# Probability evictions split between ScalarE and VectorE, the end of both roundings moved to GpSimd

## The edit

Quarters 0 and 1 of the probabilities are still copied out by ScalarE and counted by `s_pte`; quarters 2 and 3 are copied by VectorE behind `low_keys` and counted by the new `s_ptd`. The second half of both roundings, the subtraction of MAGIC, is issued on GpSimd; `s_xr` and `s_gr` count the first halves and `s_xq` and `s_gq` now count the second. The intermediate `gr` has two buffers in another part of `y_flat`.

```diff
--- before.py
+++ after.py
@@ -198,11 +198,11 @@
 
         s_kt, s_kte, s_klo, s_sc, s_max, s_nb, s_exp = sems("kt kte klo sc max nb exp")
 
-        s_pt, s_pte, s_pv, s_o, s_ot, s_ote = sems("pt pte pv o ot ote")
-
-        s_ao, s_aoe, s_xq, s_xt, s_xte = sems("ao aoe xq xt xte")
-
-        s_h, s_gelu, s_gq, s_gt, s_gte, s_f, s_fin = sems("h gelu gq gt gte f fin")
+        s_pt, s_pte, s_ptd, s_pv, s_o, s_ot, s_ote = sems("pt pte ptd pv o ot ote")
+
+        s_ao, s_aoe, s_xr, s_xq, s_xt, s_xte = sems("ao aoe xr xq xt xte")
+
+        s_h, s_gelu, s_gr, s_gq, s_gt, s_gte, s_f, s_fin = sems("h gelu gr gq gt gte f fin")
         s_out = [sem("s_out0"), sem("s_out1")]
 
         bank = ctx.enter_context(nc.psum_tensor("bank", [P, 8, 512], F32))
@@ -317,7 +317,7 @@
         o_out = y_flat[:, 13568:14080].rearrange("p (s n) -> p s n", s=2)
         ao_sb = y_flat[:, 14080:14592].rearrange("p (s n) -> p s n", s=2)
         hid = y_flat[:, 8192:10240].rearrange("p (s n) -> p s n", s=2)
-        gr = y_flat[:, 10240:11264]
+        gr = y_flat[:, 4096:6144].rearrange("p (s n) -> p s n", s=2)
 
         w1 = kv_new[:].rearrange("p b n -> p (b n)")
         w2 = w2_in[:]
@@ -575,6 +575,16 @@
             pool.wait_ge(s_old, 16 * B)
             for n in range(B):
                 written(n)
+
+            for n in range(B + 2):
+                if 0 <= n - 1 < B:
+                    pool.wait_ge(s_xr, n)
+                    nc.gpsimd.tensor_scalar(xq[:, n - 1, :], xr[:, (n - 1) % 2, :], MAGIC, None, ALU.subtract).then_inc(s_xq, 1)
+                if 0 <= n - 2 < B:
+                    pool.wait_ge(s_gr, n - 1)
+                    if n >= 4:
+                        pool.wait_ge(s_gt, n - 3)
+                    nc.gpsimd.tensor_scalar(gq[:, n % 2, :], gr[:, n % 2, :], MAGIC, None, ALU.subtract).then_inc(s_gq, 1)
 
         @block.scalar
         def _(act):
@@ -723,9 +733,9 @@
                 w = 2 * P if n < 2 else 4 * P
                 nc.scalar.copy(kq_hi[:, n % 2, 0:w], bank[:, 0, 0:w]).then_inc(s_kte, 1)
 
-            def probabilities_out(n, q0, q1):
-
-                for q in range(q0, q1):
+            def probabilities_out(n):
+
+                for q in range(2):
                     act.wait_ge(s_pt, 4 * n + q + 1)
                     if n >= 2:
                         act.wait_ge(s_pv, n - 1)
@@ -748,19 +758,17 @@
                         act.wait_ge(s_ao, n - 2)
                     nc.scalar.copy(oT[:, 1 - s, :, :].rearrange("p k n -> p (k n)"), bank[:, 0, 0:DM]).then_inc(s_ote, 1)
                 if n < B:
-                    probabilities_out(n, 0, 2)
+                    probabilities_out(n)
                 if n + 2 < B:
                     keys_out(n + 2)
                 if 0 <= n - 1 < B:
                     act.wait_ge(s_ao, n)
                     if n >= 3:
-                        act.wait_ge(s_xq, 2 * n - 4)
+                        act.wait_ge(s_xr, n - 2)
                     nc.scalar.copy(ao_sb[:, 1 - s, :], bank[:, 7, 0:DM]).then_inc(s_aoe, 1)
-                if n < B:
-                    probabilities_out(n, 2, 4)
                 if 0 <= n - 2 < B:
                     if n >= 4:
-                        act.wait_ge(s_gq, 2 * n - 6)
+                        act.wait_ge(s_gr, n - 3)
                     act.wait_ge(s_h, n - 1)
                     nc.scalar.activation(hid[:, s, :], bank[:, 3:5, :].rearrange("p a n -> p (a n)"),
                                          ACT.Gelu, scale=back[:, 0, n - 2:n - 1]).then_inc(s_gelu, 1)
@@ -1127,7 +1135,7 @@
                 nc.vector.tensor_tensor(kq_lo[:, n % 2, 0:w], bank[:, 0, 0:w], kq_hi[:, n % 2, 0:w].bitcast(F32),
                                         ALU.subtract).then_inc(s_klo, 1)
 
-            def quantised(src, dst, rounded, which, n, done):
+            def quantised(src, rounded, which, n, done):
 
                 nc.vector.tensor_reduce(amax[:, which, n:n + 1], src, AX.X, ALU.max, apply_absolute_value=True).then_inc(s_dve, 1)
                 dve.wait_ge(s_dve, step.next())
@@ -1141,8 +1149,14 @@
                 dve.wait_ge(s_dve, step.next())
                 nc.vector.tensor_scalar(rounded, src, qscale[:, which, n:n + 1], MAGIC, ALU.mult,
                                         ALU.add).then_inc(done, 1)
-                dve.wait_ge(done, 2 * n + 1)
-                nc.vector.tensor_scalar(dst, rounded, MAGIC, None, ALU.subtract).then_inc(done, 1)
+
+            def probabilities_out(n):
+
+                for q in range(2, 4):
+                    dve.wait_ge(s_pt, 4 * n + q + 1)
+                    if n >= 2:
+                        dve.wait_ge(s_pv, n - 1)
+                    nc.vector.tensor_copy(tr[:, n % 2, q * 512:(q + 1) * 512], bank[:, 5 + q % 2, :]).then_inc(s_ptd, 1)
 
             dve.wait_ge(s_wq, 4)
             low_keys(0)
@@ -1178,11 +1192,13 @@
                     masked(n + 1)
                 if n + 2 < B:
                     low_keys(n + 2)
+                if n < B:
+                    probabilities_out(n)
                 if 0 <= n - 1 < B:
                     dve.wait_ge(s_aoe, n)
                     if n >= 3:
-                        dve.wait_ge(s_xq, 2 * n - 4)
-                    quantised(ao_sb[:, 1 - s, :], xq[:, n - 1, :], xr[:, 1 - s, :], 0, n - 1, s_xq)
+                        dve.wait_ge(s_xq, n - 2)
+                    quantised(ao_sb[:, 1 - s, :], xr[:, 1 - s, :], 0, n - 1, s_xr)
                 if 0 <= n - 3 < B:
                     m, t = n - 3, 1 - s
                     dve.wait_ge(s_gt, m + 1)
@@ -1192,10 +1208,8 @@
                 if 0 <= n - 2 < B:
                     dve.wait_ge(s_gelu, n - 1)
                     if n >= 4:
-                        dve.wait_ge(s_gt, n - 3)
-                    if n >= 3:
-                        dve.wait_ge(s_gq, 2 * n - 4)
-                    quantised(hid[:, s, :], gq[:, s, :], gr, 1, n - 2, s_gq)
+                        dve.wait_ge(s_gq, n - 3)
+                    quantised(hid[:, s, :], gr[:, s, :], 1, n - 2, s_gr)
 
         @block.tensor
         def _(pe):
@@ -1453,7 +1467,7 @@
 
             def ffn_input(m):
 
-                pe.wait_ge(s_xq, 2 * m + 2)
+                pe.wait_ge(s_xq, m + 1)
                 pe.wait_ge(s_o, 2 * min(m + 2, B))
                 for k in range(KD):
                     last = nc.tensor.transpose(bank[:, 7, k * 64:(k + 1) * 64].bitcast(BF16), xq[:, m, k * P:(k + 1) * P], identb[:])
@@ -1467,7 +1481,7 @@
                         pe.wait_ge(s_x1, B)
                         pe.wait_ge(s_x1e, B)
                     else:
-                        pe.wait_ge(s_pte, 4 * n + q - 1)
+                        pe.wait_ge(s_ptd if q < 2 else s_pte, 2 * n + q - 1)
                         if q == 1 and n >= 4:
                             pe.wait_ge(s_gte, n - 3)
                     for c in range(4 * q, 4 * q + 4):
@@ -1499,8 +1513,8 @@
 
             def rounded(m):
 
-                pe.wait_ge(s_gq, 2 * m + 2)
-                pe.wait_ge(s_pte, 4 * min(m + 4, B))
+                pe.wait_ge(s_gq, m + 1)
+                pe.wait_ge(s_ptd, 2 * min(m + 4, B))
                 for c in range(FFT):
                     last = nc.tensor.transpose(bank[:, 6, c * 64:(c + 1) * 64].bitcast(BF16),
                                                gq[:, m % 2, c * P:(c + 1) * P], identb[:])
@@ -1508,7 +1522,8 @@
 
             def weighted(n):
 
-                pe.wait_ge(s_pte, 4 * n + 4)
+                pe.wait_ge(s_pte, 2 * n + 2)
+                pe.wait_ge(s_ptd, 2 * n + 2)
                 if n:
                     pe.wait_ge(s_aoe, n)
                 for h in range(AH):
```

## The computation

```python
scores = jnp.where(allowed, scores, -jnp.inf)
p = jax.nn.softmax(scores, axis=-1)
o = jnp.einsum('bghts,bgsd->bghtd', p, v_all)
attn = jnp.einsum('bto,do->btd', o, Wo)

def _bitlinear(x, w):
    rms = jax.lax.rsqrt(jnp.maximum(jnp.mean(w * w), EPS))
    w_quant = jnp.clip(jnp.round(w * rms), -1.0, 1.0) / rms
    scale = 127.0 / jnp.maximum(jnp.max(jnp.abs(x), axis=-1, keepdims=True), EPS)
    x_quant = jnp.clip(jnp.round(x * scale), -128.0, 127.0) / scale
    return jnp.einsum('bsd,fd->bsf', x_quant, w_quant)

out = _bitlinear(gelu(_bitlinear(attn, w1)), w2)      # w1: 1024 x 256, w2: 256 x 1024
x = x + out
```

## Baseline

| | before |
|---|---|
| time, median of 3 | 540.27 us (539.41 to 543.8) |
| profiled execution: time | 543.36 us |
| profiled execution: span | 541.6 us |
| PE busy | 472.3 us (87%) |
| DVE busy | 371.7 us (69%) |
| ACT busy | 238.2 us (44%) |
| POOL busy | 203.2 us (38%) |
| in 480 to 490 us: PE, DVE, ACT, POOL busy of 10 us | 8.96, 8.34, 9.69, 0.00 |
| in 530 us to the end (11.6 us): PE, DVE, ACT, POOL busy | 4.76, 6.26, 1.11, 0.00 |

### Its profile

How to read it: one execution, slowest core, us unless ns; L and a number is a source line. 1 busy time by engine, 2 the same in 40 slices (tenths; PEclk the granted TensorE clock), 3 DMA queues, 4 the chain that set the end, 5 groups by cost and what they waited for, 6 DMA issues and landing times.

```text
span 541.6 us, 9507 instructions
## 1 busy us (share of the span) xinstructions
PE 472.3 (87%) x3506; PEld 391.2 (72%) x3506; DVE 371.7 (69%) x666; ACT 238.2 (44%) x482; POOL 203.2 (38%) x143
## 2 busy tenths in 40 slices
PE   6899999999999799699999986989782389889874
PEld 2489888898888688598988864866561288777752
DVE  1887765957859959849475565777675366788565
ACT  0253343433434234134343332432631388899841
POOL 0673784957938239622130054113222740000000
PEclk9999999999999799899999997999897589899897
DMA  8376131151321321302300081000000110000000
GB/s 273 146 225 219 41 151 43 39 194 39 104 90 39 104 90 39 159 34 59 135 0 1 1 317 55 10 10 12 10 10 30 49 43 1 2 12 20 11 12 30
DMA packets 14619, 38.64 MB, mean 71 GB/s; under 512 B 2869, under 2 KB 6457, under 8 KB 14208
## 3 DMA queue, kind: packets, MB, share of 16 engines
q1 hardware_dynamic: 13184, 35.98, 18.7%
q0 software_dynamic: 1408, 2.33, 1.7%
HBM read 36.96 MB, written 2.23 MB: 72 GB/s over the span
## 4 chain that ended last, share of the span: by engine, by line
PE 27%; issue 17%; DVE 9%; ACT 8%; POOL 4%; DMA 1%; DVEq 0%; POOLq 0%; ACTq 0%
ACT nwt L715 3%; POOL rbuf L558 3%; PE bank L1312 3%; PE bank L1264 3%; DVE decay L868 2%; PE bank L1474 2%; PE bank L1486 2%; PE bank L1279 2%; PE bank L1244 1%; PE bank L1517 1%; PE bank L1246 1%; PE bank L1247 1%; ACT y_T L765 1%; ACT L715 1%; PE bank L1280 1%
## 5 line engine op out<-in xcount | busy, mean ns | idle before, releaser
L868 DVE TENSOR_TENSOR_SCAN decay<-dec_b,con 128x1024 f32<-128x1024 f32 x32 | 86.9, 2773 | 0.5 <-DMA dec_b<-dec_scratch 0.5
L893 DVE TENSOR_TENSOR ysum<-bank,xd 128x512 f32<-128x512 f32 x32 | 22.1, 691 | 63.1 <-ACT xd L608 31.9
L599 ACT COPY bcT<-bank 128x512 f32<-128x512 f32 x64 | 37.7, 588 | 61.9 <-PE bank L1247 61.8
L1345 PE MATMUL bank<-woutT,y_T 128*128 128x257 f32 x256 | 62.3, 400 | 0.0
L1345 PEld LDWEIGHTS bank<-woutT,y_T 128*128 128x128 f32 x256 | 50.9, 201 | 10.1 <-issue 2.9
L617 ACT ACTIVATE sz<-bank 128x512 f32<-128x512 f32 x32 | 19.1, 598 | 78.5 <-PE bank L1281 78.5
L1244 PE MATMUL bank<-h0hi,wbc_hi 128*128 128x512 f32 x128 | 51.4, 402 | 0.0
L1246 PE MATMUL bank<-h0lo,wbc_hi 128*128 128x512 f32 x128 | 50.0, 390 | 0.0
L1247 PE MATMUL bank<-h0hi,wbc_lo 128*128 128x512 f32 x128 | 49.8, 389 | 0.0
L896 DVE TENSOR_TENSOR y_T<-ysum,sz 128x512 f32 (+1 forms) x32 | 45.6, 1425 | 6.0 <-DVE ysum L893 5.1
L412 POOL TENSOR_TENSOR wxz_hi<-wxz,zero 128x1024 fp32r<-128x1024 f32 x8 | 15.1, 1893 | 83.8 <-PE bank L1293 83.8
(11 more groups left out here) (229 smaller groups left out, 1154.2 us busy)
## 6 DMA issues: line engine op xcount, KB each, us to landing
dec_b<-dec_scratch SPq DMA_DIRECT2D x32, 512.0 KB, 5.7
wbc<-in_wbc SPq DMA_DIRECT2D x8, 512.0 KB, 6.3
wxz<-in_wxz SPq DMA_DIRECT2D x8, 512.0 KB, 3.5
woutT<-in_woutT SPq DMA_DIRECT2D x1, 2080.0 KB, 10.9
x<-in_x SPq DMA_DIRECT2D x2, 512.0 KB, 4.9
kv_new<-in_w SPq DMA_DIRECT2D x1, 1024.0 KB, 7.8
w_in<-in_w SPq DMA_DIRECT2D x1, 1024.0 KB, 9.9
newkv_scratch<-kvrow SPq DMA_DIRECT2D x8, 128.0 KB, 1.7
```

The lines of the kernel that those rows point to most:

```text
L599: nc.scalar.copy(bcT[:, m, half * HALF:(half + 1) * HALF], bank[:, u % 2, :]).then_inc(s_bc, 1)
L868: nc.vector.tensor_tensor_scan(decay[:, h, :], dec_b[:, h, :], eye, 0.0, ALU.mult, ALU.add).then_inc(s_scan, 1)
L1345: last = nc.tensor.matmul(bank[:, 4 + n % 2, 0:DM + 1], y_T[:, c, n * T:(n + 1) * T], woutT[:, c, 0:DM + 1], start=c == 0, stop=c == FT - 1)
```

## A guess before measuring

The prediction took a loop through TensorE and ScalarE to bound the steady attention steps (0 us saved). Drain +2.6 us and start +1.5 us made about +4 us: 544.3 us, range 540.0 to 549.5.

## Timing with the edit

Change in run time: +2.0%.

The changed kernel took 552.05 us (median of 4 runs, 550.55 to 552.51) against 539.91 us (4 runs, 539.41 to 543.8): a ratio of 1.0204, 95% interval 1.0152 to 1.0256. Two repeats on other chips gave 1.016 (1.0079 to 1.0241) and 1.0062 (1.0024 to 1.0099). How far such ratios can be trusted is shown by the kernel before, timed against itself three more times: 1.0061, 0.9943 and 0.9966. All three comparisons find the changed kernel slower, by 0.6 to 2%, but one program differs from itself by up to 0.6% in the same way, so the times alone do not settle the size of the loss; the traces say where it is. Times are medians of all runs, ratios are formed without runs over 1.5% above the fastest of the same kernel, so the two need not agree exactly.

The account below looks back on a forecast made before the run.

Parts of the forecast that it names:

- Start, priced at +1.5 us: Steps 0 and 1: VectorE's two copies behind its low-key subtraction delay the weighted products, +1.1 us in step 1; +1.5 taken.
- Steady steps, priced at 0 us: Steady attention steps: two copies of about 0.53 us taken from ScalarE only lengthen its wait; 0 us saved per step.
- Drain, priced at +3.6 us for two subtractions: Last two batches: GpSimd's subtraction, estimated 2.4 us against VectorE's 0.69, costs 1.7 us plus 0.1 handover, twice: +3.6 us.
- The gain of 1.0 us ahead of the last heads: In the drain: VectorE gains back 0.7 and 0.3 us by no longer subtracting ahead of the last heads.
- The rival that GpSimd slows VectorE by working beside it: Attention steps, posed with a follow-up run: GpSimd beside VectorE makes them 2 to 4 us slower; no chance given.

## Review

### Why the prediction was wrong

The forecast was 544.3 us (540.0 to 549.5); 552.05 us was measured.

**The main cause.** The change makes the attention steps 5.7 us longer: 116.7 us from the table load ahead of the first exponentials to the end (mean of three traces) against 111.0 us (four traces of the kernel before). It is the sum of a start that is 4.8 us longer (32.3 against 27.5 us from that load to the first Gelu), a drain that is 5.1 us longer (15.9 against 10.9 us from the last Gelu's start to the end) and 4.1 us less in between (68.4 against 72.6 us). With only the copies moved to VectorE the start took 32.1 us and the drain 11.0; with only the subtractions moved to GpSimd the start took 27.7 us and the drain 16.1. With the copies of the first two steps put back on ScalarE and the last two large subtractions put back on VectorE, the start took 26.8 us, the drain 11.4, 106.9 us in all, and the kernel took 542.88 us, 0.9955 of the kernel before.

**Start, priced at +1.5 us: the step that failed.** The prediction said that VectorE would do its two copies only behind its low-key subtraction and so hold up TensorE's weighted products, by 1.1 us in step 1 and perhaps as much in step 0. The wait was named rightly: TensorE's gap grew from 0.73 to 1.79 us in step 0 and from 0.72 to 0.99 us in step 1. But it was priced as time handed on once, with TensorE's speed unchanged. In the changed kernel the granted clock, at 1.00 ahead of the gap of step 0, was 0.50 (the 1.2 GHz level) from 444 to 454 us, beginning 0.6 us into the products, where the kernel before had 1.00 in the same work. The 32 weighted products of step 0 took 6.56 instead of 3.79 us, and the work from there to the products of step 1 took 7.29 instead of 5.06 us. In all four traces with the early copies on VectorE the gap was 1.56 to 1.79 us and the start took 32.1 to 32.5 us; in all seven without them the gap was 0.73 to 0.82 us and the start took 26.8 to 27.9 us. The Trainium skill, "TensorE: Matmul & The Clock Gate", Part 1, says that the slow state is the default and that activity releases the clock; the trace agrees: the clock stood at 0.50 while TensorE idled behind the table load (434 to 436 us), came up to 1.00 in the matmuls that followed (by 441 us), and fell again in step 0 only in the kernels with the longer gap.

**Steady steps, priced at 0 us: right for the middle ones.** The prediction held that the loop is closed by TensorE's chain into `hidden` and the Gelu table load behind it, so that two copies less on ScalarE only lengthen its wait. From the third Gelu on the step stayed at 11.7 and 11.3 us and the wait went from 0.27 to 1.41 us. From the first to the second Gelu it was not so (below).

**Drain, priced at +3.6 us for two subtractions: mis-sized.** GpSimd took 2.77 us for 128x1024, not the estimated 2.4 us, against 0.69 us on VectorE: 2.1 us more each. The transposes behind the first went from 0.62 to 1.04 us, with the granted clock at 0.61 in that stretch (535 to 540 us) and at 1.00 where the kernel before had them (530 to 535 us). In the first pair of traces (one of each kernel, on the first chip) the drain grew by 4.7 us.

**The gain of 1.0 us ahead of the last heads: right, and too small as the only gain.** VectorE no longer subtracts there, and in the first pair the step before the next-to-last Gelu went from 8.74 to 7.73 us. Not seen were two others. From the first to the second Gelu it took 10.4 us instead of 11.5 in the traces of the kernel before at full clock: there the table load comes ahead of the wait for `hidden` (row below), so ScalarE's free time does count. And the traces of the kernel before have one or two stretches of lower clock between the first and the last Gelu (0.66 from 510 to 515 us in the first trace; steps of 12.85 to 13.1 us, or a step of 9.9 to 10.0 us ahead of the next-to-last Gelu), the changed kernel none. With either half of the change alone such stretches were there too (71.95 and 72.53 us from the first to the last Gelu). Timeline of the changed kernel, where the load starts 0.5 us before the products that its Gelu needs:

```profile
465.00 1.28 ACT L773 ACT_TABLE_LOAD   x1
...
465.50 0.81 PE L1510 MATMUL bank<-w1q,y_T 128*128 128x512 bf16 x3
```

**Where the sum looked right by luck.** The prediction's terms add up to about +4 us for attention, and in the first pair the part behind the table load grew by 3.95 us. That is luck: it was +4.5 and +4.7 us at the ends and -5.25 us in between, against +1.5, +3.6 and -1.0.

**What no term covered.** In the first pair a further 5.15 us stood ahead of the first exponentials, in code that the change does not touch. Repeated traces of the unchanged kernel put that landmark anywhere from 429.1 to 435.2 us, the changed one's at 432.9 to 434.3 us. So a difference of this size comes about without the change, and the first trace of the kernel before is the earliest of all eleven. Whether an altered program brings a smaller early loss is not shown. On a later chip the ratio was 1.0062. What stays open: on the first chip all four runs of the kernel before were below 544 us and all four of the changed one above 550 us, and only one of each was traced, so it is not shown how much of those 12 us the early part carried there. Not shown either is why the clock stays up between the Gelus.

The rival that GpSimd slows VectorE by working beside it does not hold: 16 further subtractions of 0.95 and 3.27 us on GpSimd, awaited by nobody, left 109.5 us behind the table load and VectorE's durations as they were.

### What to carry to other kernels

Price a shift of work between engines at three places: in the steady loop, in the first steps and in the drain. Here the loop had slack and both ends had none, so the move is better made for the middle batches only: 106.9 us behind the table load in its one trace, against 109.2 to 112.7 for the kernel before. When a delay falls just ahead of a run of matmuls, price the run at the lower clock too: in step 0 a gap of about 1 us more cost almost 5 us, though a gap of 0.99 us in step 1 left the clock at 1.00. And trace the unchanged kernel more than once before an early difference in untouched code is read as an effect.

### What was not expected of the hardware

- GpSimd took 2768 ns for a subtraction of a constant from 128x1024 (float32 in, bfloat16 out) and 850 ns for 128x256, four and three times VectorE's 694 and 294 ns. The Trainium skill, "GPSIMD Engine Reference", section 4.1, calls one-input work on GpSimd roughly line-rate; the trace does not agree, and the measurement decides.
- VectorE's scan with two inputs and GpSimd's two-input operations held each other up when they met: in the changed kernel the fourth scan, from 43.7 us on beside both of GpSimd's operations, took 3.92 instead of 2.26 us, and the second of these, a subtraction that began inside it, 4.20 instead of 2.39 us. "SBUF — State Buffer" of the Trainium skill, "Who interferes with whom", says that a VectorE instruction with two SBUF inputs contends with a GpSimd instruction that reads SBUF; the trace agrees. Which of them meets which depends here on when one transfer lands (scans from 34.4 us or from 36.0 to 39.3 us).
- ScalarE's Gelu table load stands behind the wait for TensorE in the steady steps (1.41 us idle, then 1.28 us of load) and ahead of it in the first two, where the code has one wait in front of the Gelu instead of two. That the number of waits is the reason is not shown; a load ahead of the wait in every step was not tried.
